# Per-sequence weight mixing in four row groups of 32 rows, with a fourth store buffer and two evicting engines

## The edit

A step's contraction is cut to what is not zero. Four row groups of 32 rows each hold 8 experts x 4 outputs; a matmul takes 32 rows and 16 sequences x 4 outputs = 64 columns, and the four groups write four different banks. The host lays out the weights, the mask and the conditions accordingly. A step has two halves of four banks. Steps 0 and 1 stand ahead of the scores of group 0, use banks 4 to 7 and are evicted by ScalarE alone; from step 2 the halves alternate between two sets of banks, and VectorE evicts row groups 2 and 3. A fourth store buffer is made of `stage`, `ys` and half of `sxt`, stored with three DMAs; the first load into `stage` moves behind all stores. The waits of group 1 for stores move with the buffers.

```diff
-OB = P // E
-NOB = D // OB
+OB = 32 // E
+NOB = D // (4 * OB)
-RING = 3
-PREP_BANKS = 4
+RING = 4
+HALF_NOB = NOB // 2
+BY_SCALAR = 2
+RING_AT = (1, 2, 0)
...
+        def kept_by_scalar(u):
+            return 4 * u + 4 if u < 2 * BY_SCALAR else 8 * BY_SCALAR + 2 * (u + 1 - 2 * BY_SCALAR)
+        def taken_by_vector(u):
+            return 0 if u < 2 * BY_SCALAR else 2 * (u + 1 - 2 * BY_SCALAR)
+        def prep_bank(u, r):
+            return bank[r] if u >= 2 * BY_SCALAR and u % 2 else bank[4 + r]
+        def slot_free(n):
+            return n // RING * (16 if n % RING < 3 else 48)
+        def to_ring(copy, n, half, r, signal):
+            src = prep_bank(2 * n + half, r)[:, :].rearrange("p (m b o) -> p m b o", m=HALF_NOB, b=QB)
+            if n % RING < 3:
+                parts = [ring[:, RING_AT[n % RING], :, half * HALF_D:half * HALF_D + HALF_D]]
+            elif half == 0:
+                parts = [stage[:, :].rearrange("p (b o) -> p b o", b=QB)]
+            else:
+                parts = [ring_ys, ring_sxt]
+            m = HALF_NOB // len(parts)
+            for k, buf in enumerate(parts):
+                last = copy(buf.rearrange("p b (m r o) -> p r m b o", m=m, r=4)[:, r, :, :, :], src[:, k * m:(k + 1) * m, :, :])
+            last.then_inc(signal, 1)
...
 def prep_to_memory(n):
-                sp.wait_ge(s["prep_kept"], START + (n + 1) * NOB // 2)
-                sp.dma_start(z_weights[:, q * QB:(q + 1) * QB, c, :], ring[:, (n + 1) % RING, :, :]).then_inc(s[f"prep_out{n % RING}"], 16)
+                sp.wait_ge(s["prep_kept"], START + kept_by_scalar(2 * n + 1))
+                if n >= BY_SCALAR:
+                    sp.wait_ge(s["prep_taken"], START + taken_by_vector(2 * n + 1))
+                if n % RING < 3:
+                    sp.dma_start(z_weights[:, q * QB:(q + 1) * QB, c, :], ring[:, RING_AT[n % RING], :, :]).then_inc(s[f"prep_out{n % RING}"], 16)
+                else:
+                    sp.dma_start(z_weights[:, q * QB:(q + 1) * QB, c, 0:HALF_D], stage[:, :]...).then_inc(s["prep_out3"], 16)
+                    sp.dma_start(z_weights[:, q * QB:(q + 1) * QB, c, HALF_D:HALF_D + QUARTER_D], ring_ys).then_inc(s["prep_out3"], 16)
+                    sp.dma_start(z_weights[:, q * QB:(q + 1) * QB, c, HALF_D + QUARTER_D:D], ring_sxt).then_inc(s["prep_out3"], 16)
...
-            weights_in(0)
             x_in(1)
...
             for r in range(RING):
-                sp.wait_ge(s[f"prep_out{r}"], START + len(range(r, NPREP, RING)) * 16)
+                sp.wait_ge(s[f"prep_out{r}"], START + slot_free(NPREP + r))
+            weights_in(0)
...
 def sequence_weights(n):
-                for m in range(NOB // 2):
-                    ...
-                    for k in range(2):
-                        last = mm(o[:, k * QB * OB:(k + 1) * QB * OB], c2_w_s[:, 2 * m + k, c * P:(c + 1) * P],
-                                  cond_block[:, q * QB:(q + 1) * QB, :]..., True, True)
+                for half in range(2):
+                    u = 2 * n + half
+                    if n == 0:
+                        wait("c2_masked", 2 * half + 2)
+                    if 1 <= u <= 2 * BY_SCALAR:
+                        wait("prep_kept", kept_by_scalar(u - 1))
+                    if u == 2 * BY_SCALAR + 1:
+                        wait("x1t_kept", 1)
+                    if u >= 2 * BY_SCALAR + 2:
+                        wait("prep_kept", kept_by_scalar(u - 2))
+                        wait("prep_taken", taken_by_vector(u - 2))
+                    for m in range(HALF_NOB):
+                        for r in range(4):
+                            g = slice(32 * r, 32 * r + 32)
+                            last = mm(prep_bank(u, r)[:, m * QB * OB:(m + 1) * QB * OB], c2_w_s[g, half * HALF_NOB + m, c * P:(c + 1) * P],
+                                      cond_block[g, q * QB:(q + 1) * QB, :]..., True, True)
                     last.then_inc(s["prep_ready"], 1)
...
-            sequence_weights(0)
+            for n in range(BY_SCALAR):
+                sequence_weights(n)
             decayed_scores(0)
             attended(0)
             wait("weights_in", W_IN)
             output_projection(0)
-            for n in range(1, NPREP):
+            for n in range(BY_SCALAR, NPREP):
                 sequence_weights(n)
...
 def keep_sequence_weights(n):        (ScalarE; VectorE has the same with r in 2, 3 and signal prep_taken)
-                for m in range(NOB // 2):
-                    nc.scalar.copy(...).then_inc(s["prep_kept"], 1)
+                for half in range(2):
+                    u = 2 * n + half
+                    wait("prep_ready", u + 1)
+                    for r in range(4 if n < BY_SCALAR else 2):
+                        to_ring(nc.scalar.copy, n, half, r, s["prep_kept"])
...
 ScalarE, group 1
-            wait("prep_out2", 2 * 16)
-            wait("prep_out0", 3 * 16)
+    before keep_x1:        wait("prep_out0", 2 * 16)
+    before exponentials:   wait("prep_out2", 2 * 16)
 VectorE, group 1, before keep_z
-                    wait("prep_out2", 2 * 16)
-                    wait("prep_out0", 3 * 16)
+                    wait("prep_out0", 2 * 16)
```

More of the change, by code:

```diff
@@ L65, with bass_adaln_attn_ffn @@
 NPREP = NQ * CH
-RING = 3
-PREP_BANKS = 4
+RING = 4
+HALF_NOB = NOB // 2
+HALF_D = D // 2
+QUARTER_D = D // 4
+BY_SCALAR = 2
+RING_AT = (1, 2, 0)
 PW = PV + 2
-def bass_adaln_attn_ffn(nc, x_t, cond_t, cond_er_in, w_base, b_base, lora_a, lora_b, wq, wk, wv, wo, cs_w1, cs_b1, cs_w2,
+def bass_adaln_attn_ffn(nc, x_t, cond_go_in, cond_er_in, w_base, b_base, lora_a, lora_b, wq, wk, wv, wo, cs_w1, cs_b1, cs_w2,
                         cs_b2, decay, c2_w, c2_mask, c2_bias, ln1_g, ln1_b, ln2_g, ln2_b, fq, fk, fv, fo, fg,
@@ L116, in bass_adaln_attn_ffn @@
         cond_er = sb("cond_er_s", [P, B])
+        cond_go = sb("cond_go_s", [P, B])
         own_row = sb("own_row", [P, OB])
@@ L173, in bass_adaln_attn_ffn @@
         x1_keep = carve([P, NT, D])
-        ring = arena[:, E * WE - RING * QB * D:E * WE].rearrange("p (r b o) -> p r b o", r=RING, b=QB)
+        ring = arena[:, E * WE - 3 * QB * D:E * WE].rearrange("p (r b o) -> p r b o", r=3, b=QB)
         tick_s = sb("tick_s", [P, 2])
@@ L250, in bass_adaln_attn_ffn @@
         ys = sb("ys", [P, YB, D])
-        names = ("early_in first_in weights_in masked_in c2_masked cond_spread pairs_cleared v_ones prep_ready prep_kept wz_in xt_in consts_made mask_done derived setup_steps decay_steps ffn_steps route_steps table_steps high_rows ticks "
+        names = ("early_in first_in weights_in masked_in c2_masked cond_spread pairs_cleared v_ones prep_ready prep_kept prep_taken wz_in xt_in consts_made mask_done derived setup_steps decay_steps ffn_steps route_steps table_steps high_rows ticks "
                  "lora_ready lora_kept y0_ready y0_kept cs1_ready cs1_kept cs2_ready lc_kept lam_made v_ready v_kept "
@@ L284, in rows_done @@
             return j * ST if j < FULL else FULL * ST + (j - FULL)
+        def kept_by_scalar(u):
[6 more added lines that the diff above has]
+            return n // RING * (16 if n % RING < 3 else 48)
+        ring_ys = ys[:, :, :].rearrange("p y d -> p (y d)").rearrange("p (b o) -> p b o", b=QB)
+        ring_sxt = sxt[:, 2:4, :, :].rearrange("p k q t -> p (k q t)").bitcast(F32).rearrange("p (b o) -> p b o", b=QB)
+        def to_ring(copy, n, half, r, signal):
[10 more added lines that the diff above has]
+            last.then_inc(signal, 1)
         block = ctx.enter_context(nc.Block())
@@ L290, in bass_adaln_attn_ffn @@
         first_loads = [
-            (ident, ident_in), (decay_s, decay), (cs_b2_s, cs_b2), (cs_b1_s, cs_b1), (cs_w1_s, cs_w1), (wv_s, wv),
+            (ident, ident_in), (cond_go, cond_go_in), (decay_s, decay), (cs_b2_s, cs_b2), (cs_b1_s, cs_b1), (cs_w1_s, cs_w1), (wv_s, wv),
             (cs_w2_s, cs_w2), (wk_s, wk), (wq_s, wq)]
@@ L344, in prep_to_memory @@
                 q, c = n // CH, n % CH
-                sp.wait_ge(s["prep_kept"], START + (n + 1) * NOB // 2)
-                sp.dma_start(z_weights[:, q * QB:(q + 1) * QB, c, :], ring[:, (n + 1) % RING, :, :]).then_inc(s[f"prep_out{n % RING}"], 16)
+                sp.wait_ge(s["prep_kept"], START + kept_by_scalar(2 * n + 1))
[4 more added lines that the diff above has]
+                else:
+                    sp.dma_start(z_weights[:, q * QB:(q + 1) * QB, c, 0:HALF_D], stage[:, :].rearrange("p (b o) -> p b o", b=QB)).then_inc(s["prep_out3"], 16)
+                    sp.dma_start(z_weights[:, q * QB:(q + 1) * QB, c, HALF_D:HALF_D + QUARTER_D], ring_ys).then_inc(s["prep_out3"], 16)
+                    sp.dma_start(z_weights[:, q * QB:(q + 1) * QB, c, HALF_D + QUARTER_D:D], ring_sxt).then_inc(s["prep_out3"], 16)
             def z_in(i):
@@ L695, in sequence_weights @@
                 q, c = n // CH, n % CH
-                for m in range(NOB // 2):
[L697 to L702, removed]
-                    for k in range(2):
```

(50 more changed lines are left out.)

## The program it belongs to

```python
def _L0_cond2_ref(x, y, weight, mask, bias):      # y: 64 sequences x 8, weight: 8 x 256 x 256
    masked_w = weight * mask[None, :, :]
    w_bot = jnp.einsum('bg,got->bot', y, masked_w)  # 64 matrices of 256 x 256
    return jnp.einsum('bnt,bot->bno', x, w_bot) + bias
...
x = x + attn(cond(x, cond_8))
x = x + ffn(_L0_cond2_ref(x, cond_8, weight, mask, bias))
```

## Where the time went without the edit

| | before |
|---|---|
| median of 3 runs | 1117.4 us (1116.78 to 1119.05) |
| profiled execution | 1115.26 us, span 1113.5 us |
| TensorE (PE) busy | 1009.6 us, 91% |
| VectorE (DVE) busy | 704.8 us, 63% |
| ScalarE (ACT) busy | 446.6 us, 40% |
| GpSimd (POOL) busy | 363.1 us, 33% |
| granted TensorE clock, mean | 0.962 |
| moved by DMA | 131.72 MB |

### Its profile

The page is one execution under the profiler, slowest core; times in us unless marked ns, Lnnn a source line. Parts: engine busy times, 40 slices in busy tenths (PEclk is TensorE's granted clock), DMA queues, the critical chain, the costliest instruction groups (busy, mean ns, idle before and its releaser), DMA issues.

```text
span 1113.5 us, 31293 instructions
## 1 busy us (share of the span) xinstructions
PE 1009.6 (91%) x10616; PEld 841.8 (76%) x10617; DVE 704.8 (63%) x1780; ACT 446.6 (40%) x940; POOL 363.1 (33%) x377
## 2 busy tenths in 40 slices
PE   5799999999999999999999872499999999999985
PEld 4687777778777787777877551388888888888864
DVE  3402678878888888888888636356555555565543
ACT  2365454445554455544544340223323333233221
POOL 3300123324433244333433244024333333333322
PEclk9899999999999999999999875699999999999998
DMA  8598224331433224331343377464433333333321
GB/s 286 174 320 284 72 74 152 133 108 62 151 143 131 84 96 151 139 131 65 120 151 133 131 285 252 93 198 64 57 50 52 54 48 51 52 48 43 42 34 20
DMA packets 104521, 131.72 MB, mean 118 GB/s; under 512 B 56640, under 2 KB 93696, under 8 KB 96928
## 3 DMA queue, kind: packets, MB, share of 16 engines
q1 hardware_dynamic: 85552, 107.63, 29.6%
q0 software_dynamic: 13488, 18.27, 9.5%
q10 hardware_dynamic: 5440, 5.28, 1.5%
HBM read 63.39 MB, written 58.44 MB: 109 GB/s over the span
## 4 chain that ended last, share of the span: by engine, by line
PE 52%; issue 24%; DVE 14%; POOL 5%; DMA 1%; ACTq 1%; ACT 1%; SPq 0%; POOLq 0%; DVEq 0%
PE bank L578 52%; DVE w_all L1290 5%; DVE w_all L1284 2%; POOL shift L503 2%; POOL rstd L495 1%; POOL rstd L508 1%; DVE w_all L1298 1%; DVE w_all L1310 1%; DVE w_all L1305 1%; DVE w_all L1287 1%; DMA rows_by_expert<-rows,pos_u 1%; DVE w_all L1339 1%; DVE w_all L1280 1%; DMA rows_by_expert<-pad_row 1%; POOL rows_by_expert L525 0%
## 5 line engine op out<-in xcount | busy, mean ns | idle before, releaser
L578 PE MATMUL bank<-w_all 32*128 32x64 f32 (+5 forms) x6016 | 448.6, 279 | 35.0 <-DVE w_all L1310 10.7
L578 PEld LDWEIGHTS bank<-w_all 32*128 32x128 f32 (+4 forms) x6016 | 348.4, 158 | 113.2 <-issue 50.3
L578 PE MATMUL bank<-sxt,w_all 128*128 128x256 f16 (+1 forms) x1872 | 202.9, 265 | 30.9 <-DMA sxt<-rows_by_expert 30.2
L1183 ACT ACTIVATE stage<-bank,b_all 128x256 f32<-128x256 f32 (+1 forms) x312 | 124.9, 452 | 258.1 <-PE bank L578 257.2
L578 PEld LDWEIGHTS bank<-sxt,w_all 128*128 x1872 | 173.7, 98 | 55.7 <-issue 32.9
L578 PE MATMUL bank<-w_all,hid_s 128*128 x1704 | 192.5, 273 | 5.9 <-DVE hid_s L1583 5.3
L578 PEld LDWEIGHTS bank<-w_all,hid_s 128*128 128x128 f16 x1704 | 165.4, 98 | 28.0 <-issue 8.9
L564 POOL DMA_INDIRECT out<-ys,tails x71 | 115.4, 1625 | 30.6 <-issue 27.5
L1581 DVE CAST hid_s<-stage 128x512 f16<-128x512 f32 (+1 forms) x156 | 63.6, 408 | 82.1 <-ACT stage L1183 78.4
L1583 DVE TENSOR_TENSOR hid_s<-stage,hid_s 128x512 f16<-128x512 f32 (+1 forms) x156 | 100.6, 645 | 5.4
L490 POOL TENSOR_TENSOR pool_tick<-pool_tick 128x1 f32<-128x1 f32 x87 | 20.4, 234 | 249.6 <-DMA out<-ys,tails 112.4
(11 more groups left out here) (175 smaller groups left out, 1025.3 us busy)
## 6 DMA issues: line engine op xcount, KB each, us to landing
stage<-fw SPq DMA_DIRECT2D x16, 1024.0 KB, 6.8
z_weights<-w_all SPq DMA_DIRECT2D x8, 2048.0 KB, 8.4
w_all<-z_weights SPq DMA_DIRECT2D x16, 1024.0 KB, 6.5
w_split<-hid_s SPq DMA_DIRECT2D x16, 1024.0 KB, 4.9
w_all<-w_split SPq DMA_DIRECT2D x8, 2048.0 KB, 7.8
w_all<-x_t SPq DMA_DIRECT2D x16, 256.0 KB, 3.0
out<-acc ACTq DMA_DIRECT2D x16, 256.0 KB, 2.1
sxt<-rows_by_expert SPq DMA_TRANSPOSE x156
```

The lines of the kernel that those rows point to most:

```text
L578: return nc.tensor.matmul(o, l, r, start=first, stop=last, skip_group_check=True)
L1183: last = A(hid[:, f, 0:n_rows], bank[n][:, (f % 2) * TB:(f % 2) * TB + n_rows], ACT.Gelu_apprx_tanh, scale=1.0 / W_SCALE, bias=b1_all[:, b ...
```

## A guess before measuring

The prediction took TensorE to set the pace, with the DMA engines close behind. Its terms, 26 - 8 - 2 = 16 us off 1117.4, gave 1102 us, range 1097 to 1110.

## Timing with the edit

The edit hardly moved the run time (+0.45%).

| | before | after |
|---|---|---|
| median of 20 runs each | 1117.39 us (1114.49 to 1123.95) | 1122.38 us (1116.70 to 1130.69) |
| ratio to before, 95% interval | | 1.0045 [1.0027, 1.0064] |
| span of the profiled execution | 1113.5 us | 1118.1 us |
| TensorE busy | 1009.6 us | 1001.7 us |
| granted clock, mean | 0.962 | 0.938 |

The kernel became 0.45% slower, about 5 us. Later runs stood on other chips, where the kernel before took 1119.5 to 1122.4 us in the median; so experiments are told as ratios to the kernel before, run beside them on the same chip. The profiled executions of the kernels with fillers in all steps and with all 128 rows were over 1.5% longer than the fastest of the same kernel, and the ratios leave such executions out.

A forecast was written before the change was run, and what follows sets the result against it.

The forecast's parts named there:

- A step would cost 4.1 us: Steps of the mixed weights: 128 records of 32x128 by 32x64 at 32 ns each, priced from the scores.
- six steps 26 us less than seven wide ones: Behind the output projection: six new steps take 25 us instead of 50.5 for seven, 26 us less.
- The second step ahead of the scores would give back 8 us: Ahead of group 0's scores: ScalarE copies alone, turns add 9 us, scores start near 45 instead of 36.56.
- A busier TensorE would shorten the low stretch of 40 to 45 us by 1 to 2 us: Slow clock of 0.50 at 40 to 45 us: 1 to 2 us less if busier TensorE avoids it.
- 26 - 8 - 2: Whole kernel: saving behind the output projection, second-step loss and slow-clock term, summed to 16 us off 1117.4.
- Evictions would keep up: Steps behind the output projection: two copies of about 0.6 us per engine in each half step keep up.
- Stores would end late but hidden: Around group 1: stores end near 95 to 105 us, but their waits come late; small packets stay hidden.
- that rival: Stores gate group 1: small packets take 11 us each, engines wait past 110 us, about 1122 us; chance of slower 0.04.

## Looking back

### Why the prediction was wrong

**The main cause.** TensorE ran most of the new matmuls at half its clock. They make the mixed weights, in eight steps, two ahead of the scores of group 0 (those of its linear attention) and six behind its output projection; group 1, the second of 16 groups of sequences, starts after them. In the kernel after, the granted clock was 0.50 (1.2 GHz) from about 27 to 64 us and from 78 to 105 us; before it was so only from about 38 to 49 us in this part. That the clock costs the time is shown in two places:

- In front: idle-filling matmuls of 128 rows by 256 columns ahead of the first scores, which only add work, kept the clock at 1.00 to beyond 45 us. The scores of group 0 started 6.5 us sooner, and the kernel took 0.9932 of the time before, where the change takes 1.0045.
- Behind: a probe that keeps the 32 rows but gives each weight load 256 columns instead of 64 in the six steps does twice the work in columns (and makes other weights). Its clock stayed at 1.00 there, the steps took 21.7 us instead of 36.3, and group 1 started at 89.34 instead of 101.15 us, 1.7 us of that being there already at the output projection. Ratio 0.9926.

The two together started group 1 at 83.91 us, ratio 0.9880, 1.6% or 18 us under the change. In the change itself the last 381 records of the six steps took 20.75 us at 0.50; at the 1.73 us for 64 records that it had at 1.00 they would take 10.3. So the clock cost an estimated 10.4 us there, and a gap of 3.75 us in the middle of the steps came on top.

**What drops the clock behind the output projection stays open.** The form with 256 columns also halves the weight loads and instructions of a half step and has no gap, and these weren't separated. In all five traces with 64 columns by 32 rows and nothing between them TensorE stood for 0.56 to 4.03 us within the steps, and the clock fell 0.7 to 3.1 us after it came to stand; with 256 columns it stood for 0.27 us at most and the clock stayed up. So a gap as what sets off the fall isn't excluded. Nor do 64 columns always go with the low clock: with 64 columns on all 128 rows the six steps took 163.94 us at 0.50 without a break in one execution, while three of five took 1208.5 to 1209.6 us against 1290.1 to 1291.1, 82 us less. That is half of 163.94, so by this estimate they ran the steps at 1.00. Two things are shown. Work without a break doesn't bring the clock back by itself: it stayed at 0.50 from 80 to 95 us of the change with TensorE busy 5.00 of 5.00 us. And it isn't the DMA load: with one eighth of the stores the clock was 0.50 at a DMA share of 0.16, and with 256 columns it was 1.00 at 1.03.

The Trainium skill, "TensorE: Matmul & The Clock Gate", section "What's actually happening", says that the default state is the throttled one and that activity releases it, with two states of 1.2 and 2.4 GHz. The traces agree on the two states, 0.50 and 1.00; but with TensorE busy 5.00 of 5.00 us by the profile the change stayed at 0.50.

**Point by point.**

- *A step would cost 4.1 us, six steps 26 us less than seven wide ones.* This is the step that failed. The price came from scores that ran at the full clock, and the prediction took it that the new matmuls would get that clock too. At the full clock the new step is even cheaper, 3.46 us (two halves of 1.73). At 0.50 a half takes 3.45 us and a step 6.9, hardly less than the old one. From the output projection to group 1 the saving was 11.4 us (52.96 to 41.57). The price of the old step was also too high: 7.2 us gave 50.5 for seven, but they took 48.74, 6.96 a step, since the output projection ahead of them took 3.55 at 0.50.
- *The second step ahead of the scores would give back 8 us.* It was 14.1 us (scores at 50.65 instead of 36.56). With fillers holding the clock they started at 44.16 us: 7.6 us are the turns of matmuls and copies, as forecast, and 6.5 us the clock. With one step there the scores started at 37.05 us and the time was 0.9944 of the kernel before, 1% under the change. That placement was a part of the loss.
- *A busier TensorE would shorten the low stretch of 40 to 45 us by 1 to 2 us.* Wrong in direction: the low stretch in front grew from 10 to 37 us. (The forecast's text counted this as a gain, its sum, 26 - 8 - 2, as a loss.) TensorE waited from 24.8 to 29.5 us for two masked quarters, then took turns with ScalarE. Waiting for each quarter alone moved the fall only from about 27 to 29 us (ratio 1.0007, interval [0.9976, 1.0037]): the turns count too.
- *Evictions would keep up.* Right: each engine's two copies took 1.07 and 1.29 us of a half of 1.73.
- *Stores would end late but hidden; if they gated group 1, the time would be 1122 us.* The number of that rival was met by luck, from another cause. Cutting the stores to an eighth gave 1.0016 [0.9985, 1.0047], not told apart from the change, though its trace goes from the output projection to group 1 in 37.6 instead of 41.6 us. Stores start to bind once the clock is up: with 256 columns ScalarE waited 5.8 us for the fourth buffer.
- *Not foreseen:* TensorE stands for 3.75 us in the middle of the six steps; and group 1 starts at 0.50, so that its first part, up to the scores, takes 2.1 us more (18.93 to 20.99 us).

The sum of the prediction, redone: 15.1 lost up to the output projection, 11.4 won behind it, 2.1 lost in group 1, together 5.75 us at the scores of group 1, against a forecast gain of 16. Most of the miss is the saving behind the output projection, 11.4 instead of 26. The range of 1097 to 1110 us held no case in which the new matmuls change the clock.

### What to carry to other kernels

A faster form of matmul is priced at the clock it will get, not at the clock of the row that the price is read from. Before packing small matmuls into row groups, look at the granted clock that they get, in several executions. Here 64 columns for each load of weights on 32 rows came to half the clock in every trace and 256 kept the full one, so a block structure that keeps the moving operand wide (all 64 sequences by 4 outputs here) is one to try; it wasn't tried in a form that computes the right weights. Where two engines take turns on one set of buffers, look at the granted clock of that stretch and of the one behind it, before work is moved there.

### What the runs showed of the hardware

- A busy TensorE can stay at 0.50: in the change from 80 to 95 us with 5.00 of 5.00 us busy, records of 32x64; with all 128 rows for 163.94 us without a break; and with fillers in all steps from 60 to 115 us, though over a third of that time was 128x256 work. In the change it rose some 4 us after the 128x256 work of group 1 began (101.15, up near 105 us).
- One kernel can have either level over the same instructions: with 64 columns on 128 rows, times near 1209 and 1290 us, as 163.94 us of work at 0.50 or half of that would give (an estimate; only the long kind was traced).
- Work that nobody needs can pay: 26 matmuls into an unread bank took the ratio from 1.0045 to 0.9932. It isn't reliable: two more ahead of each later half step gave times from 1112 to 1144 us.
- Narrow f32 matmuls go at the pace of their weight loads: with 128 rows by 64 columns a record took 217 ns at 0.50, as long as one by 256 columns at 1.00, and four times the 54 ns (3.45 us / 64) that four row groups side by side took for one at that clock. A load of 32 rows is as long as one of 128: shortest 181 and 186 ns in the two traces. By the Trainium skill, "TensorE: Matmul & The Clock Gate", section "LDWEIGHTS (loading the stationary operand)", "it's the 128 columns that matter"; these numbers agree.
- TensorE stood for 3.75 us at 75 us though nothing that the profile shows held it, 1.36 us with an eighth of the stores. In that gap lies one packet on the instruction queue (window 76 to 80 us):

```profile
q8 instruction: 1, 0.02, 1.4%
```

The Trainium skill, "Runtime: NRT & Kernel Launch", section "Instruction fetch mechanics", has instructions refilled in 16 KiB blocks, the cost "mostly hidden". In the five traces with 64 columns by 32 rows and nothing between them TensorE resumes 2.1 to 2.6 us after such a packet (here 78.84 after one between 76.25 and 76.50), whatever the length of the gap, and with an eighth of the stores the packet lies ahead of the gap (71.75 to 72.00, resumed at 74.33). That the gap is a refill which comes late, behind stores or not, fits this but is argued, not shown; if it is one, its cost isn't hidden here.
